# Order of ScalarE's copies and exponentials, and place of the second key part, in a two-layer attention kernel

## The edit

TensorE: in round 2 the second key part goes ahead of the scores. VectorE: in round 2 it reads the keys ahead of the maxima. ScalarE: in every round the copy of the transposes goes ahead of the exponentials, and in rounds 0 to 2 so does the reading of the round's second fill.

```diff
 # TensorE
                 for i in range(GROUPS):
                     for r in range(4):
+                        if r == 2 and i + 2 < GROUPS:
+                            project_keys(i + 2, range(s.CC // 2, s.CC)).then_inc(misc_psum, 1)
                         if i + 1 < GROUPS:
                             scores(i + 1, r)
                         fill((i, r, 0))
-                        if r == 2 and i + 2 < GROUPS:
-                            project_keys(i + 2, range(s.CC // 2, s.CC)).then_inc(misc_psum, 1)
                         transpose_probs(i, r)
                         fill((i, r, 1))
 # ScalarE
                         read_fill((i, r, 0))
+                        keep_probs(i, r)
+                        if r < 3:
+                            read_fill((i, r, 1))
                         if i + 1 < GROUPS:
                             exponentials(i + 1, r)
-                        keep_probs(i, r)
-                        read_fill((i, r, 1))
+                        if r == 3:
+                            read_fill((i, r, 1))
 # VectorE
+                        if r == 2:
+                            read_fill((i, 1, 0))
                         if i + 1 < GROUPS:
                             maxima(i + 1, r)
                         if r == 0:
                             read_fill((i, 0, 0))
-                        if r == 2:
-                            read_fill((i, 1, 0))
```

## What the kernel has to compute

```python
q = split_heads(x @ Wq); k, v = split_heads(context @ Wkv)
k = concat(null_k, k); v = concat(null_v, v)
attn = softmax((q * scale) @ k.T)
out = layernorm((attn @ v) @ Wout) * ln_scale + ln_bias
x = x + tanh(g_xattn[1]) * out      # then experts: router, top 2 of 8
```

## Baseline

| | before |
|---|---|
| time, median of 3 | 1827.59 us |
| profiled execution: time, span | 1830.33 us, 1828.6 us |
| TensorE (PE) busy | 1696.2 us, 93% |
| VectorE (DVE) busy | 1195.2 us, 65% |
| ScalarE (ACT) busy | 1045.7 us, 57% |
| granted TensorE clock, mean | 0.983 |
| row maxima L2049, one | 1223 ns |
| exponential L1888, one of two in a round | 674 ns |
| copy of transposes L1926, one | 1019 ns |
| normalization L2063, one of two in a round | 486 ns |

### Its profile

The page is one execution under the profiler, slowest core; times in us unless marked ns, Lnnn a source line. Parts: engine busy times, 40 slices in busy tenths (PEclk is TensorE's granted clock), DMA queues, the critical chain, the costliest instruction groups (busy, mean ns, idle before and its releaser), DMA issues.

```text
span 1828.6 us, 27461 instructions
## 1 busy us (share of the span) xinstructions
PE 1696.2 (93%) x9294; PEld 1082.1 (59%) x9294; DVE 1195.2 (65%) x2830; ACT 1045.7 (57%) x2160; POOL 375.5 (21%) x374
## 2 busy tenths in 40 slices
PE   5899998899799899999999999999998888999998
PEld 3455555455455345444554455444645788999997
DVE  3867876876778667555567457664676688666632
ACT  2467666666666656655555546555455466666621
POOL 2101110120011010000000000200021467777721
PEclk9899999999999999999999999999999899999999
DMA  3000000010003009200000000100001757777775
GB/s 104 1 24 1 1 24 1 1 28 3 1 1 138 2 2 347 73 24 1 1 1 23 1 1 1 58 2 1 13 25 56 227 148 218 214 210 198 218 230 161
DMA packets 121147, 127.10 MB, mean 70 GB/s; under 512 B 9904, under 2 KB 116400, under 8 KB 121008
## 3 DMA queue, kind: packets, MB, share of 16 engines
q1 hardware_dynamic: 113280, 116.68, 20.2%
q0 software_dynamic: 7152, 8.66, 2.6%
q10 hardware_dynamic: 576, 0.00, 0.0%
HBM read 96.46 MB, written 29.77 MB: 69 GB/s over the span
## 4 chain that ended last, share of the span: by engine, by line
PE 53%; DVE 5%; DVEq 1%; issue 1%; SPq 1%; ACT 0%; DMA 0%; POOLq 0%
PE psum L2497 8%; PE psum L1845 6%; PE psum L1716 6%; PE psum L1700 6%; PE psum L1722 5%; PE psum L1831 5%; PE psum L2515 4%; PE psum L1707 3%; PE psum L2472 3%; PE psum L1756 2%; PE psum L2482 1%; DVE moe_w_lo L2615 1%; DVE l_k_lo L2109 1%; DVE l_k_hi L2107 1%; PE psum L2454 0%
## 5 line engine op out<-in xcount | busy, mean ns | idle before, releaser
L1273 DVE TENSOR_REDUCE l_tile_max<-psum 128x1 f32<-128x512 f32 x512 | 342.1, 689 | 109.9 <-PE psum L951 108.2
L1121 ACT ACTIVATE l_probs<-psum 128x1024 f32<-128x1024 f32 x256 | 248.3, 1022 | 105.7 <-PE psum L963 102.0
L951 PE MATMUL psum<-l_kT,l_qT 128*128 128x512 f32 x512 | 238.3, 473 | 40.1 <-DVE l_tile_max L1273 36.8
L2049 DVE TENSOR_REDUCE l_row_max<-psum 128x2 f32<-128x1024 f32 x124 | 151.6, 1223 | 140.7 <-PE psum L1700 139.9
L2784 POOL TENSOR_TENSOR moe_w_lo<-moe_w,moe_w_hi 128x512 fp32r<-128x512 f32 x128 | 179.9, 1407 | 92.7 <-ACT moe_w_hi L2568 91.6
L951 PEld LDWEIGHTS psum<-l_kT,l_qT 128*128 128x128 f32 x512 | 98.0, 192 | 132.3 <-DVE l_tile_max L1273 111.7
L1888 ACT ACTIVATE l_probs<-psum,l_neg_max 128x512 f32<-128x512 f32 x248 | 167.2, 674 | 0.0
L963 PE MATMUL psum<-l_qT,l_kT 128*128 128x512 f32 x512 | 160.4, 397 | 1.7 <-ACT l_probs L1121 1.5
L1831 PEld LDWEIGHTS psum<-ident,l_probs 128*128 128x128 f32 x1024 | 120.5, 143 | 68.8 <-issue 53.1
L2599 ACT ACTIVATE moe_gate<-psum 128x256 f32<-128x256 f32 (+1 forms) x184 | 64.7, 352 | 158.7 <-PE psum L2497 98.5
L2497 PE MATMUL psum<-moe_xs_hi,moe_w_hi 128*128 128x256 f32 x512 | 148.0, 289 | 1.4 <-DVE moe_xs_lo L2625 1.4
(11 more groups left out here) (361 smaller groups left out, 3278.6 us busy)
## 6 DMA issues: line engine op xcount, KB each, us to landing
moe_w<-in_moe_w SPq DMA_DIRECT2D x276, 256.0 KB, 4.6
moe_sorted_x<-l_null_cols SPq DMA_DIRECT2D x1, 17680.0 KB, 56.4
moe_xs<-moe_sorted_x SPq DMA_DIRECT2D x16, 272.0 KB, 2.9
moe_w<-in_ctx SPq DMA_DIRECT2D x8, 512.0 KB, 3.6
moe_w<-in_ctxT SPq DMA_DIRECT2D x4, 1024.0 KB, 5.7
moe_w<-in_wkv SPq DMA_DIRECT2D x2, 2048.0 KB, 15.7
x_resid<-in_x SPq DMA_DIRECT2D x4, 512.0 KB, 11.0
out_x<-x_resid SPq DMA_DIRECT2D x4, 512.0 KB, 4.4
```

Of the source, the lines that this page charges most:

```text
L951: nc.tensor.matmul(bank(max_bank(m)), qT[:, q % SLOTS, h, t * P:(t + 1) * P], kT[:, q % SLOTS, h // 2, half * BANK:(half + 1) * BANK], sta ...
L1121: nc.scalar.activation(probs[:, n % PT_RING], wide(2 * (n % 2)), ACT.Exp, scale=SCALE).then_inc(exp_done, 1)
L1273: nc.vector.reduce_max(tile_max[:, q % 2, t, h, half:half + 1], bank(max_bank(m)), AX_X).then_inc(max_read, 1)
L2049: nc.vector.reduce_max(row_max[:, t, :], wide(2 * (t % 2)).rearrange("p (j m) -> p j m", j=2), AX_X)
```

## A guess before measuring

It took TensorE to set the second layer's pace, busy in nearly every 20 us stretch. Sum: 1827.6 - 9.4 (key-copy waits) + 5 (later normalizations) - 1 (clock) = 1822 us, range 1816 to 1828.

## On the chip

Change in run time: -0.33%.

| | before | after |
|---|---|---|
| time, median of 10 runs each | 1828.64 us | 1823.24 us |
| ratio, 95% interval | | 0.9967 (0.9957 to 0.9978) |
| span of the profiled execution | 1828.6 us | 1822.8 us |
| second layer in the trace (its first scores to the last copy of a group's result) | 684.49 to 1426.32: 741.83 us | 686.55 to 1421.51: 734.96 us |
| TensorE's idle time until the second key copy | 9.4 us | none |

5.4 us came off the median. In the traces the second layer is 6.9 us shorter; the first layer, whose code is the same, ended 2.1 us later in this one execution, and what follows the second layer took 1.0 us less.

The account below looks back on a forecast made before the run.

Parts of the forecast that it names:

- All 9.4 us of waits for the second key copy go: Third round of second-layer groups: 14 waits of TensorE in five kinds of fill vanish, covered by scores and transposes; -9.4 us.
- ScalarE's new order as a price only: ScalarE copies transposes (1.01 us) ahead of exponentials; fourth-round exponentials come about 0.7 us later, and normalization with them.
- About 5 us come back as later normalizations, 0.7 us in each of seven places: Fourth rounds without a fill at their end, where weights already wait for normalized probabilities: about 7 x 0.7 = 5 us.
- The granted clock would give back 1 us: Three groups where null scores follow the wait, about 1.8 us each: one may stay at full clock without it; -1 us.
- No cost of the new place of the key part: Third round on TensorE: the forecast's sum charged nothing for putting the second key part ahead of the scores.
- The rival, 0.7 us in all 31 groups from the later exponentials: Fourth-round exponentials delay TensorE in every group: 22 us against 9.4, giving 1840 us; slower by over 0.2% had chance 0.08.

## Afterwards

### Why the prediction was right, and where its sum was not

It said 1822 us; the time was 1823.24 us against 1828.64 before. **The main cause is the one it named:** with the second key part and its copies ahead of the third round's scores and maxima, the second copy ends before the round's last fill needs the bank, so 14 waits, 9.4 us of idle TensorE, are gone from the trace. With ScalarE's new order kept and the key part put back behind the scores, all 14 waits were back and the kernel took 1832.78 us, 9.5 us more than with the whole change. With the key part put back in only the three groups whose third round ends in the null scores, it took 1832.06 us, and the second layer 742.02 us against 734.96 with the whole change (741.83 before).

- *All 9.4 us of waits for the second key copy go.* They went, and the term was too small. Against the kernel with ScalarE's order alone, nine groups that lose such a wait at full clock and gain no other are 0.74 to 0.80 us shorter each, though their third round holds 0.15 us more (below). So a wait cost about 0.9 us where its row shows 0.68 us of idle time; 14 at that price are 12.6 us, an estimate.
- *ScalarE's new order as a price only.* The prediction charged it and gave it no credit. It is what lets the gain through: with the key part moved and ScalarE's order of before the kernel took 1846.34 us, because the exponentials, now later, held up the copy of the transposes and the reading of fills, and TensorE idled about 22 us for them (10.5 + 11.4). With ScalarE's order alone it took 1832.78 us. Each half is slower than the kernel before; together they are 5.4 us faster.
- *About 5 us come back as later normalizations, 0.7 us in each of seven places.* TensorE's idle time for normalized probabilities rose by 6.3 us, from 3.9 to 10.2, in seven places, so the size was near. The reason, the copy ahead of the fourth round's exponentials, holds for 2.5 us of it: with that order undone in the fourth round alone 7.7 us of this idle time stayed, the second layer was 3.4 us shorter and the kernel took 1821.0 us. Two waits rose from 0.4 and 0.5 us to 1.6 and 1.7 and did not change in that run; with ScalarE's order alone they were 0.4 and 0.5 us, so their growth belongs to the key part's move, which the step left out. At the first of them VectorE works almost without a gap from the first key copy, at 987.05 us, to the end of the last normalization, at 998.12 us, and the transposes start at 998.18; the maxima in between stand behind the key copies. The rest is at the end of the layer, where a wait of 3.0 us was 4.4 even with the fourth round as before; with ScalarE's order alone it was 5.4.
- *The granted clock would give back 1 us, as one fall of three, at 1.8 us each, might stay away.* This term was mis-sized. After the change the clock fell behind none of the three null scores, and a fall costs less than 1.8 us. With ScalarE's order alone a group with the wait took 23.06 us at full clock and 24.64 with the fall, 1.6 us more. In the kernel before the three groups took 24.24, 24.02 and 24.00 us, in sum 3.1 us above 23.06 each: an estimate of what the falls cost there, as ScalarE's order differs. Against it stands that the clock was lower near the end of the layer after the change (0.95, 0.84 and 0.95 in the stretches from 1360 to 1420 us, before 1.00, 1.00 and 0.91). The prediction has no term for that, and no run separated its cost.
- *No cost of the new place of the key part.* This term was missing. Twelve groups that had no wait for the second key copy became 0.11 to 0.21 us longer. Their third round took 4.69 to 4.70 us before and with ScalarE's order alone, and 4.84 to 4.85 in every kernel that has the key part ahead there, so the cost is that of the key part's place. If it is the same in all 30 groups that have a second key part, it is 4.5 us, an estimate. What makes it is argued and not shown: the key part fills the whole array (128*128 in the trace), the scores use halves of its rows (64*128), the value products halves of its columns (128*64), and with the key part between value products and scores TensorE changes its tiling four times in the round instead of three. The Trainium skill says in "TensorEngine Tiling (Array Packing)", section "Key Properties", that a change of tiling mode drains the engine; the 0.15 us agree with that, and no run here changes the tiling by itself.
- *The rival, 0.7 us in all 31 groups from the later exponentials.* It did not come about: TensorE waited for normalized probabilities in seven places, and in the other groups the delay stayed hidden, as foreseen.

So the time came out near the forecast in part by luck: two gains that were too small and a cost that was missing nearly cancel. With the sizes found here, -12.6 + 6.3 - 3.1 + 4.5 = -4.9 us; a further 1.1 us of TensorE's idle time went in smaller waits, among them 1.3 us for the copy of the transposes. The second layer is 6.9 us shorter, so about 1 us stays open, and more if the lower clock at its end is charged.

### What to carry to other kernels

When an engine in order is close to the limit, find the one wait that it pays for (here a bank that VectorE frees 0.7 us late) and move the producer ahead by one block; then follow what that delays on the other engines, since the move paid only with the second reordering and cost 18 us without it (1846.34 us against 1828.27). Price a wait by more than its idle time (here 0.9 us for 0.68), and by more again ahead of thin work, as the clock may fall behind it. And compare groups that should not have changed: a constant shift in them, here 0.15 us, is a cost of the order itself.

### What the runs showed of the hardware

- A wait of 0.68 us followed by the 16 null products of 16 columns (1.96 us together) was followed by a fall of TensorE's clock from 2.4 to 1.2 GHz in all three such groups of the kernel before (0.91 over 20 us, with transposes behind it of 1.97 us that otherwise take 1.04 to 1.09), in all three with the key part put back in these groups only, and in one of three with ScalarE's order alone. Without the wait it fell in none of nine (the whole change, the key part moved alone, the fourth round's order undone). With these products, then, the fall came with the wait in seven places of nine, and the wait alone does not settle it. Nor does every fall need one: in the whole change the router's scores at 1375.02 us (16 products of 8 columns, 1.92 us together), with no wait ahead of them, were followed by a fall, with transposes of 1.97 us at 1379.30; without the fourth round's new order the same products, again with no wait, were not. The Trainium skill, "TensorE: Matmul & The Clock Gate", section "What's actually happening", says that the gate follows how busy the engine has been lately; seven falls of nine with the wait and none of nine without it agree.
- The first layer's end, in code that is the same, lay between 681.72 and 686.69 us in six traces. Differences of a few us between single executions are best read from the part that was changed.
